# Four fused layers on eight cores: the left branch of the recurrent block ahead of its gates, and the carry inside a decay

## The chip, the cores and the metric

The kernel runs on the eight cores of one Trainium2 chip, without any exchange between them. A core has five engines with queues of their own: TensorE (PE, with its weight loads as PEld), VectorE (DVE), ScalarE (ACT), GpSimd (POOL) and SyncE (SP), which here only issues transfers. They wait for each other on semaphores. The metric is the device time of one launch in microseconds, that of the slowest core; lower is better.

## The reference

The input is x of 4 sequences x 256 positions x 256 features. Four layers follow, each with a sum to its input and a layer norm behind it: a Griffin-like block with a gated recurrence, a ternary feed-forward, a retention layer with 16 heads, and a sum over eight factors. The change lies in the first layer:

```python
xn = rmsnorm(x, norm1_w)
left = gelu(xn @ left_W + left_b)
right = rg_lru(causal_depthwise_conv(xn @ right_W + right_b, conv_w, conv_b), ...)
x1 = left * right @ out_W + out_b + x
...
# rg_lru(x):
r = sigmoid(x @ ga_W + ga_b)
i = sigmoid(x @ gx_W + gx_b)
log_a = -8.0 * softplus(a_param) * r
a = exp(log_a)
b = sqrt(-expm1(2.0 * log_a)) * (i * x)
h[t] = a[t] * h[t - 1] + b[t]          # as an associative scan over positions
```

## The kernel before

Each core owns one half (128 positions) of one sequence. Since the recurrence and the retention look back, a core also computes the half before its own, called PAST (h = 0), beside OWN (h = 1). A core with the first half of a sequence gets the same data twice and an input `carry` of 0; the others get a `carry` of 1. The kernel is written by hand: the order of the code of an engine is the order of its queue, and every wait is written out.

In the first layer the features lie on the partitions, in two chunks of 128 (`NC`), and the positions along the columns. A tile of one half is so 128x256: two chunks of 128 columns. TensorE's results go to seven banks that are handed out in the order of the list `FILLS`; `filled` counts the results, `drained` the evictions of each bank. The stages that the change touches, with their names:

- `xT0`, `xT1`: TensorE turns the normed input of the two halves. VectorE evicts the first into `x0T`, ScalarE the second.
- `right0`, `right1`: products with `w_right`, evicted into `right` with the bias (VectorE for the past, ScalarE for the own half). VectorE runs the convolution over four taps into `conv`.
- `ga`, `gx` of each half: products of `conv` with `w_gates`. ScalarE makes `r_gate` by a sigmoid, `tanh_y` from it with `half_decay`, and `i_x` by a sigmoid. Exp is in effect taken by a tanh: VectorE adds one (`one_tanh`) and takes the reciprocal (`w_rec`), GpSimd makes `decay` = 2 `w_rec` - 1.
- `i_x` times `conv` on GpSimd, then `lru_b` = `w_rec` times `i_x` (GpSimd for the past, VectorE for the own half), then `b_of` on VectorE with `sqrt_t`, ScalarE's square root of `tanh_y`.
- `scan` on VectorE; its result overwrites `conv`. The own scan starts from the past's last column times `carry`, which VectorE puts into `sp`.
- `left`: product with `w_left` for both halves at once behind the gates, gelu on ScalarE behind the square roots. `lru_out` on VectorE multiplies `left` and the scan into `lru_h`.
- `out0`, `out1`: TensorE opens the two banks with the bias and x0 as soon as `w_out` and the bias row have landed, runs warm-ups, and then multiplies `lru_h` by `w_out`. ScalarE takes sums of squares, GpSimd a power, VectorE the norm.
- GpSimd also adds x0 and a bias into `x0b` (in the profile `x_and_bias`), which TensorE needs behind the norm.

Warm-ups are products of `ones` into a bank that nobody reads (`unread`), whose numbers stand in the table `WARM`. A float32 product shows as two records in the profile, so two warm-ups are four. ScalarE loads another table (`ACT_TABLE_LOAD`) when the function changes to one of another set; the kernel puts such loads ahead by activations of one column into `scratch`. SyncE issues the loads in one order from the start: x, `w_right`, `w_left`, `w_gates`, the bias, `w_up`, `w_out`, and on.

Of the kernel before, what the change touches and what calls it, by code (L numbers as in the profile page):

```python
# [14 lines left out]
B, S, D = 4, 256, 256  # L15
P = 128
CORES = 8
PAST, OWN = 0, 1
# [38 lines left out]

FILLS = ["xT0", "right0", "xT1", "right1", "ga0", "gx0", "ga1", "gx1", "left", "out0", "out1", "x1T0", "x1T1"]
FILLS += ["absum0", "up1_0", "up2_0", "up1_1", "up2_1", "absum1", "up1_2", "up2_2", "down0", "down1", "x2T0", "x2T1", "absum2"]
# [3 lines left out]

WARM = {"start": 4, "xT0": 1, "xT1": 2, "conv0": 1, "conv1": 0, "scan": 3, "x1": 3, "x2": 3, "x2T": 0, "x3": 1}
NUMBER = {name: n for n, name in enumerate(FILLS)}
# [38 lines left out]
def build(nc, x_dram, row_dram, wide_dram, early_dram, table_dram, w_dram, out_dram):  # L104
# [4 lines left out]
    with ctx:  # L109
# [33 lines left out]
        stats, mv, var_eps = sb("stats", [P, 5, 6]), sb("mv", [P, 5, 2]), sb("var_eps", [P, 4])  # L143
        sp = sb("sp", [P, 9, 2])
        half_decay = sb("half_decay", [P, 2])
# [23 lines left out]
        with ExitStack() as retention:  # L169
# [16 lines left out]
            ("conv", "r_gate", "tanh_y", "one_tanh", "w_rec", "decay", "i_x", "lru_b", "lru_h", "sqrt_t"))  # L186
        left = sb("left", [P, NC, S])

# [39 lines left out]
        lr_ready = [sem("past_lr_ready"), sem("own_lr_ready")]  # L228
        start_ready = sem("carried_start_ready")

# [95 lines left out]
        def _(pe):  # L326
# [48 lines left out]
            turn("xT1", x0n[:, 1])  # L375
            warm_up(WARM["xT1"])
            right_product(1, open_bank("right1"))


            pe.wait_ge(loaded["gates"], 16)  # L380
            for h in range(NH):
                outs = [open_bank(f"{name}{h}") for name in ("ga", "gx")]
                warm_up(WARM[f"conv{h}"])
                pe.wait_ge(conv_ready, NC * (h + 1))
                for n, out in enumerate(outs):
                    for m in range(NC):
                        for k in range(NC):
                            last = add(out[:, m * P:(m + 1) * P], w_gates[:, n, k, m * P:(m + 1) * P], conv[:, h, k, :],
                                       start=(m + k == 0), stop=(k == NC - 1))
                    last.then_inc(filled, 1)  # L390


            out = open_bank("left")
            pe.wait_ge(loaded["left"], 16)
            for m in range(NC):
                for k in range(NC):
                    last = add(out[:, m * S:(m + 1) * S], w_left[:, k, m * P:(m + 1) * P], x0T[:, k, :], start=(m + k == 0),
                               stop=(k == NC - 1))
            last.then_inc(filled, 1)

# [282 lines left out]
        def _(e):  # L683
# [45 lines left out]
            e.wait_ge(softplus_act, 2)  # L729
            A(sp[:, 2, :], sp[:, 1, :], ACT.Ln, bias=1.0).then_inc(softplus_act, 1)  # L730
            wait_filled(e, "xT1")
            for c in range(NC):
                last = A(halves(x0T, OWN)[:, c, :], bank("xT1")[:, c * P:(c + 1) * P], ACT.Copy, scale=v("norm1_w", c))
            drains(last, "xT1")
            by_chunk(right[:, OWN, :, 3:], "right1", ACT.Identity, "right_b", P)

            A(scratch[:, 1:2], eps_ln[:, :], ACT.Sigmoid)
# [11 lines left out]
            for h in range(NH):  # L749
                A(sqrt_t[:, h], tanh_y[:, h], ACT.Sqrt).then_inc(sqrt_ready, 1)  # L750
            by_chunk(left, "left", ACT.Gelu, "left_b", S)

# [124 lines left out]
        def _(e):  # L877
# [82 lines left out]
            def scan(h, start):  # L960

                e.wait_ge(b_step, h + 1)
                e.wait_ge(a_ready, h + 1)
                for m in range(NC):
                    V.tensor_tensor_scan(conv[:, h, m, :], decay[:, h, m, :], lru_b[:, h, m, :], start[m], ALU.mult, ALU.add)\
                        .then_inc(scan_step, 1)

            def lru_out(h):
                e.wait_ge(scan_step, NC * (h + 1))
                TT(lru_h[:, h], halves(left, h), conv[:, h], ALU.mult).then_inc(lr_ready[h], 1)  # L970

# [17 lines left out]

            e.wait_ge(scan_step, NC)  # L990
            TS(sp[:, 8, :], conv[:, PAST, :, P - 1], carry, None, ALU.mult).then_inc(start_ready, 1)
            wait_drained(e, "left")
            lru_out(PAST)
            e.wait_ge(start_ready, 1)
            scan(OWN, [sp[:, 8, m:m + 1] for m in range(NC)])
            lru_out(OWN)
# [171 lines left out]
        def _(e):  # L1168
# [71 lines left out]
            add_factor(0)  # L1240
            e.wait_ge(conv_ready, NC * NH)
            e.wait_ge(down_b_loaded, 16)
            plus(x0b[:, :, :], x0[:, :, :], x5_sum[:, None, :].to_broadcast([P, NH, D])).then_inc(x0b_ready, 1)

            for h in range(NH):
                e.wait_ge(conv_ready, NC * (h + 1))
                wait_drained(e, f"gx{h}")
                TT(i_x[:, h], i_x[:, h], conv[:, h], ALU.mult).then_inc(ix_ready, 1)
                e.wait_ge(rec_ready, h + 1)
                TS(decay[:, h], w_rec[:, h], 2.0, -1.0, ALU.mult, ALU.add).then_inc(a_ready, 1)  # L1250
                if h == PAST:
                    e.wait_ge(ix_ready, 1)
# [112 lines left out]
```

## Time and profile before

| what | value |
|---|---|
| time, median of 3 runs (lowest to highest) | 86.41 us (85.83 to 88.15) |
| time of the profiled execution | 85.79 us |
| its span on the slowest core, core 1 | 84.0 us |
| spans of the eight cores | 82.3 to 84.0 us |
| mean granted clock of TensorE, core 1 / the others | 0.971 / 0.981 to 0.989 |
| busy share on core 1: TensorE, VectorE, ScalarE, GpSimd | 85%, 66%, 63%, 32% |

The span is the time from a core's first instruction to its last; the execution has some time around it. The granted clock is a share of the full 2.4 GHz. Busy shares of single engines don't say what bounds a kernel whose stages hand work from one engine to the next; for that the waits of a stage are read.

### The profile page before, as it was taken

What the parts mean: (1) busy time and instruction counts of PE and PEld (TensorE: products, weight loads), DVE (VectorE), ACT (ScalarE), POOL (GpSimd) and SP (SyncE); (2) the same over time, 40 slices, a digit from 0 to 9 for tenths busy, and PEclk for the clock granted to TensorE, in tenths of its full rate; (3) what the DMA queues carried; (4) which work ended last, traced back from release to release, by engine and by line L of the source; (5) the groups of instructions that cost most, each with busy time, mean ns of one, the idle gap of its engine ahead of it and who ended that gap; (6) DMA issues with size and microseconds to landing.
All of it is one profiled execution on the core that took longest, in us unless ns stands there. A gap on an engine that the chain in (4) does not pass through costs nothing.

```text
span 84.0 us, 1442 instructions; the slowest of 8 cores (82.3 to 84.0 us)
## 1 busy us (share of the span) xinstructions
PE 71.6 (85%) x498; PEld 60.9 (72%) x498; DVE 55.1 (66%) x126; ACT 52.7 (63%) x106; POOL 26.7 (32%) x54
## 2 busy tenths in 40 slices
PE   4956996999999899999988999969799985998700
PEld 3726895977767599999965999949476774886500
DVE  0051759799976999976865979985757449440170
ACT  4591239899988996855968699960461883332310
POOL 7086400936037700003089040300750674000000
PEclk9997599999999999999999999999999999999996
DMA  0979999999999999953500616161007080000001
GB/s 20 178 169 289 305 298 284 320 377 363 318 330 347 351 322 293 278 179 38 95 0 0 103 21 91 34 91 34 8 11 114 1 128 0 0 0 8 0 0 62
DMA packets 3833, 12.31 MB, mean 147 GB/s; under 512 B 433, under 2 KB 1074, under 8 KB 3314
## 3 DMA queue, kind: packets, MB, share of 16 engines
q1 hardware_dynamic: 2594, 10.04, 37.4%
q0 software_dynamic: 1088, 2.10, 15.7%
q10 hardware_dynamic: 144, 0.08, 0.4%
q8 instruction: 4, 0.07, 0.3%
q14 instruction: 3, 0.02, 0.2%
HBM read 12.08 MB, written 0.13 MB: 145 GB/s over the span
## 4 chain that ended last, share of the span: by engine, by line
PE 54%; DVE 22%; ACT 7%; DMA 6%; issue 5%; POOL 2%; SPq 1%; DVEq 0%
PE bank L337 45%; DMA w_right<-weights_in 6%; PE unread L354 4%; DVE hidden L1090 4%; PE bank L343 3%; DVE w_up_lo L976 2%; DVE hidden_lo L1021 2%; DVE probs L1133 2%; DVE conv L940 2%; POOL rs_power L1193 1%; ACT ffn_gate_ternary L772 1%; DVE stats L896 1%; SPq L302 1%; DVE w_qkvg L1037 1%; DVE x_lo L1017 1%
## 5 line engine op out<-in xcount | busy, mean ns | idle before, releaser
L354 PE MATMUL unread<-ones 128*128 128x256 f32 x36 | 11.5, 456 | 1.1 <-POOL ones L1176 1.1
L1206 POOL DMA_DIRECT2D factors<-weights_in x7 | 6.3, 894 | 19.1 <-DMA factors<-weights_in 19.1
L354 PEld LDWEIGHTS unread<-ones 128*128 128x128 f32 x36 | 7.9, 235 | 2.3 <-POOL ones L1176 1.1
L337 PE MATMUL bank<-w_qkvg,x3T 128*128 128x256 f32 (+1 forms) x20 | 5.9, 426 | 0.6 <-ACT x3T L824 0.6
L767 ACT ACTIVATE hidden_hi<-hidden 128x512 fp32r<-128x512 f32 x7 | 4.4, 632 | 2.1 <-DVE hidden L1050 1.2
L1021 DVE TENSOR_TENSOR hidden_lo<-hidden,hidden_hi 128x512 fp32r<-128x512 f32 x7 | 4.8, 686 | 0.4 <-ACT hidden_hi L767 0.2
L337 PE MATMUL bank<-conv,w_gates 128*128 128x128 f32 x32 | 4.0, 277 | 0.8 <-DVE conv L940 0.8
L1193 POOL TENSOR_TENSOR rs_power<-ssq,neg_half 128x1 f32<-128x1 f32 x4 | 2.4, 606 | 6.9 <-ACT squares_out L696 6.8
L337 PEld LDWEIGHTS bank<-w_qkvg,x3T 128*128 128x128 f32 x20 | 3.5, 190 | 1.5 <-issue 1.3
L337 PEld LDWEIGHTS bank<-conv,w_gates 128*128 128x128 f32 x32 | 3.8, 192 | 1.0 <-issue 1.0
L337 PE MATMUL bank<-x_hi,w_up_hi 128*128 128x256 f32 x24 | 3.7, 296 | 0.3 <-DVE x_lo L1017 0.3
L976 DVE TENSOR_TENSOR w_up_lo<-w_up_raw,w_up_hi 128x768 fp32r<-128x768 f32 x3 | 4.0, 1351 | 0.0
L337 PE MATMUL bank<-ffn_down_ternary,hidden_lo 128*128 128x256 f32 x16 | 3.2, 291 | 0.7 <-DVE hidden_lo L1021 0.7
L337 PEld LDWEIGHTS bank<-x_hi,w_up_hi 128*128 128x128 f32 x24 | 3.1, 188 | 1.0 <-DVE x_lo L1017 0.5
L337 PEld LDWEIGHTS bank<-x0T,w_right 128*128 128x128 f32 x16 | 2.7, 245 | 1.3 <-DMA w_right<-weights_in 1.1
L1133 DVE TENSOR_TENSOR probs<-bank,tables 128x512 f32<-128x512 f32 x4 | 2.6, 683 | 1.5 <-PE bank L337 1.5
L952 DVE RECIPROCAL w_rec<-one_tanh 128x256 f32<-128x256 f32 x2 | 3.5, 1753 | 0.1
L916 DVE TENSOR_SCALAR x1n<-x,rs_power 128x256 f32<-128x256 f32 x2 | 0.7, 360 | 4.3 <-POOL rs_power L1193 4.3
L778 ACT ACTIVATE act_out<-bank,early 128x256 f32<-128x256 f32 x6 | 2.5, 472 | 1.6 <-PE bank L337 1.4
L1090 DVE SCALAR_TENSOR_TENSOR hidden<-bank,qc,act_out 128x512 f32<-128x512 f32 x4 | 3.0, 750 | 0.8 <-ACT act_out L806 0.6
L337 PE MATMUL bank<-x0T,w_right 128*128 128x128 f32 x16 | 2.9, 336 | 0.7 <-DMA w_right<-weights_in 0.7
L1187 POOL TENSOR_SCALAR var_eps<-mv 128x1 f32<-128x1 f32 x4 | 0.9, 226 | 8.0 <-DVE mv L898 8.0
(205 smaller groups left out, 206.3 us busy)
## 6 DMA issues: line engine op xcount, KB each, us to landing
factors<-weights_in POOLq DMA_DIRECT2D x8, 256.0 KB, 4.1
w_up_raw<-weights_in SPq DMA_DIRECT2D x2, 768.0 KB, 10.4
ffn_up_raw<-weights_in SPq DMA_DIRECT2D x1, 1024.0 KB, 15.5
ffn_gate_raw<-weights_in SPq DMA_DIRECT2D x1, 1024.0 KB, 18.5
ffn_down_raw<-weights_in SPq DMA_DIRECT2D x1, 1024.0 KB, 22.3
w_qkvg<-weights_in SPq DMA_DIRECT2D x1, 1024.0 KB, 25.3
tables<-tables_in SPq DMA_DIRECT2D x1, 838.0 KB, 28.0
w_down_raw<-weights_in SPq DMA_DIRECT2D x1, 768.0 KB, 19.6
```

The costliest lines, as they stand in the source:

```text
L337: return mm(out, stationary, moving, start=start, stop=stop, skip_group_check=True)
L343: last = nc.tensor.transpose(out[:, c * P:(c + 1) * P], source[:, c * P:(c + 1) * P], ident)
L354: mm(unread[:, 0:S], ones[:, 0:P], ones[:, :], start=True, stop=True)
L767: A(hid_h[:, 2 * j:2 * j + 2, :], hid[:, j % 2], ACT.Copy).then_inc(hid_h_ready, 1)
L778: last = A(act_out[:, j % 2, m, :], bank(f"up1_{j}")[:, m * S:(m + 1) * S], ACT.Gelu, bias=v("up1_b", 2 * j + m))
L952: V.reciprocal(w_rec[:, h], one_tanh[:, h]).then_inc(rec_ready, 1)
L976: TT(w_up_l[:, k, cols], w_up_raw[:, k, cols], w_up_h[:, k, cols].bitcast(fp32), ALU.subtract).then_inc(up_lo_dve, 1)
L1021: TT(hid_l[:, 2 * j:2 * j + 2, :], hid[:, j % 2], hid_h[:, 2 * j:2 * j + 2, :].bitcast(fp32), ALU.subtract).then_inc(hid_l_ready, 1)
L1090: drains(STT(out=hid[:, j % 2], in0=chunks(bank(f"fgate_{j}")[:, :]), scalar=qc[:, :], in1=act_out[:, j % 2], op0=ALU.mult, op1=ALU.mult), ...
L1133: drains(TT(probs[:, j, :].rearrange("p (g s) -> p g s", s=P), bank(f"scores{j}")[:, :].rearrange("p (g s) -> p g s", s=P), table("causal" ...
L1193: TT(rs_power[:, i:i + 1], base, neg_half[:, :], ALU.pow).then_inc(powers_ready, 1)
L1206: e.dma_start(factors[:, :], w_dram[:, at:at + 2 * D], accum_op=ALU.add).then_inc(loaded["factors"], 16)
```

## The change

Five things change.

- The left product is made for each half by itself, `left0` between the turn of `xT1` and `right1`, `left1` behind `right1`, both ahead of the gates. The two warm-ups ahead of `right1` and the one ahead of the first gates go. `left` is laid out by halves.
- ScalarE takes the gelu of `left0` ahead of the eviction of `right1` and that of `left1` behind it, ahead of the sigmoid table. A load of the gelu table comes ahead of `x0T`. Behind the square roots the two gelus of 256 columns go, and a one-column gelu stays, which loads the table.
- GpSimd adds x0 and the bias not ahead of the first `i_x` times `conv` but behind it.
- The carry is no longer multiplied into the start of the own scan by VectorE. GpSimd multiplies the first column of the own decay by `carry` instead, and the own scan starts from the past's last column itself.
- The own scan so waits for one step more of `a_ready`, and `lru_out` of the past for the eviction of `left1`.

```diff
-WARM = {"start": 4, "xT0": 1, "xT1": 2, "conv0": 1, "conv1": 0, "scan": 3, "x1": 3, "x2": 3, "x2T": 0, "x3": 1}
+WARM = {"start": 4, "xT0": 1, "scan": 3, "x1": 3, "x2": 3, "x2T": 0, "x3": 1}
...
             turn("xT1", x0n[:, 1])
-            warm_up(WARM["xT1"])
+
+            def left_product(h, out):
+                for m in range(NC):
+                    for k in range(NC):
+                        last = add(out[:, m * P:(m + 1) * P], w_left[:, k, m * P:(m + 1) * P], halves(x0T, h)[:, k, :],
+                                   start=(m + k == 0), stop=(k == NC - 1))
+                last.then_inc(filled, 1)
+
+            pe.wait_ge(loaded["left"], 16)
+            left_product(PAST, open_bank("left0"))
             right_product(1, open_bank("right1"))
+            left_product(OWN, open_bank("left1"))
...
             A(sp[:, 2, :], sp[:, 1, :], ACT.Ln, bias=1.0).then_inc(softplus_act, 1)
+            A(scratch[:, 2:3], eps_ln[:, :], ACT.Gelu)
...
+            by_chunk(left[:, PAST], "left0", ACT.Gelu, "left_b", P)
             by_chunk(right[:, OWN, :, 3:], "right1", ACT.Identity, "right_b", P)
-
+            by_chunk(left[:, OWN], "left1", ACT.Gelu, "left_b", P)
             A(scratch[:, 1:2], eps_ln[:, :], ACT.Sigmoid)
...
-            by_chunk(left, "left", ACT.Gelu, "left_b", S)
+            A(scratch[:, 2:3], eps_ln[:, :], ACT.Gelu)
...
-                e.wait_ge(a_ready, h + 1)
+                e.wait_ge(a_ready, 2 * h + 1)
...
-            e.wait_ge(scan_step, NC)
-            TS(sp[:, 8, :], conv[:, PAST, :, P - 1], carry, None, ALU.mult).then_inc(start_ready, 1)
-            wait_drained(e, "left")
+            wait_drained(e, "left1")
             lru_out(PAST)
-            e.wait_ge(start_ready, 1)
-            scan(OWN, [sp[:, 8, m:m + 1] for m in range(NC)])
+            scan(OWN, [conv[:, PAST, m, P - 1:P] for m in range(NC)])
...
-            e.wait_ge(conv_ready, NC * NH)
-            e.wait_ge(down_b_loaded, 16)
-            plus(x0b[:, :, :], x0[:, :, :], x5_sum[:, None, :].to_broadcast([P, NH, D])).then_inc(x0b_ready, 1)
...
                 TT(i_x[:, h], i_x[:, h], conv[:, h], ALU.mult).then_inc(ix_ready, 1)
+                if h == PAST:
+                    e.wait_ge(down_b_loaded, 16)
+                    plus(x0b[:, :, :], x0[:, :, :], x5_sum[:, None, :].to_broadcast([P, NH, D])).then_inc(x0b_ready, 1)
                 e.wait_ge(rec_ready, h + 1)
                 TS(decay[:, h], w_rec[:, h], 2.0, -1.0, ALU.mult, ALU.add).then_inc(a_ready, 1)
+                if h == OWN:
+                    e.wait_ge(a_ready, NH)
+                    TS(decay[:, OWN, :, 0], decay[:, OWN, :, 0], carry, None, ALU.mult).then_inc(a_ready, 1)
```

On TensorE, from the turn of `xT1` to the own gates, there stood before (a row that waits is the first of its group; `unread<-ones` are warm-ups):

```order
L343 MATMUL bank2<-early,x1n 128x128
L354 MATMUL unread<-ones 128x256 x2
L337 MATMUL bank3<-x0T,w_right 128x128 [waits drained2]
L337 MATMUL bank3<-x0T,w_right 128x128 x3
L354 MATMUL unread<-ones 128x256 [waits gates_loaded]
L337 MATMUL bank4<-conv,w_gates 128x128 [waits conv_ready]
L337 MATMUL bank4<-conv,w_gates 128x128 x3
L337 MATMUL bank5<-conv,w_gates 128x128 x4
```

and now there stands:

```order
L342 MATMUL bank2<-early,x1n 128x128
L336 MATMUL bank3<-x0T,w_left 128x128 [waits left_loaded]
L336 MATMUL bank3<-x0T,w_left 128x128 x3
L336 MATMUL bank4<-x0T,w_right 128x128 [waits drained2]
L336 MATMUL bank4<-x0T,w_right 128x128 x3
L336 MATMUL bank5<-x0T,w_left 128x128 x4
L336 MATMUL bank6<-conv,w_gates 128x128 [waits conv_ready,drained0,gates_loaded]
L336 MATMUL bank6<-conv,w_gates 128x128 x3
L336 MATMUL bank0<-conv,w_gates 128x128 x4
```

The product of the past stands in the place of the two warm-ups, that of the own half in the place of the single one, with four matmuls of 128 columns each.

On ScalarE, from the eviction of `xT1` to the first sigmoids, there stood before:

```order
L733 ACTIVATE x0T<-bank2,early 128x128 [waits filled]
L733 ACTIVATE x0T<-bank2,early 128x128
L712 ACTIVATE right<-bank3,early 128x128 [waits filled]
L712 ACTIVATE right<-bank3,early 128x128
L737 ACT_TABLE_LOAD
L737 ACTIVATE scratch<-eps_ln 128x1
L712 ACTIVATE r_gate<-bank4,early 128x128 [waits filled]
```

and now:

```order
L730 ACT_TABLE_LOAD
L730 ACTIVATE scratch<-eps_ln 128x1
L733 ACTIVATE x0T<-bank2,early 128x128 [waits filled]
L733 ACTIVATE x0T<-bank2,early 128x128
L711 ACTIVATE left<-bank3,early 128x128 [waits filled]
L711 ACTIVATE left<-bank3,early 128x128
L711 ACTIVATE right<-bank4,early 128x128 [waits filled]
L711 ACTIVATE right<-bank4,early 128x128
L711 ACTIVATE left<-bank5,early 128x128 [waits filled]
L711 ACTIVATE left<-bank5,early 128x128
L738 ACT_TABLE_LOAD
L738 ACTIVATE scratch<-eps_ln 128x1
```

Two pairs of gelus and a table load are new ahead of the load of the sigmoid table.

On GpSimd, in the gates' stage, there stood before:

```order
L1173 TENSOR_TENSOR x0_and_bias<-x0,x5_sum 128x512 [waits down_b_loaded,conv_ready]
L1248 TENSOR_TENSOR i_x<-i_x,conv 128x256 [waits drained5,conv_ready]
L1250 TENSOR_SCALAR decay<-w_rec 128x256 [waits rec_ready]
L1253 TENSOR_TENSOR lru_b<-w_rec,i_x 128x256 [waits ix_ready]
L1248 TENSOR_TENSOR i_x<-i_x,conv 128x256 [waits drained0,conv_ready]
L1250 TENSOR_SCALAR decay<-w_rec 128x256 [waits rec_ready]
```

and now:

```order
L1242 TENSOR_TENSOR i_x<-i_x,conv 128x256 [waits drained0,conv_ready]
L1171 TENSOR_TENSOR x0_and_bias<-x0,x5_sum 128x512 [waits down_b_loaded]
L1247 TENSOR_SCALAR decay<-w_rec 128x256 [waits rec_ready]
L1253 TENSOR_TENSOR lru_b<-w_rec,i_x 128x256 [waits ix_ready]
L1242 TENSOR_TENSOR i_x<-i_x,conv 128x256 [waits drained2,conv_ready]
L1247 TENSOR_SCALAR decay<-w_rec 128x256 [waits rec_ready]
L1250 TENSOR_SCALAR decay<-decay,early 128x2 [waits a_ready]
```

The sum of x0 and the bias has moved behind the first `i_x`, whose wait is for ScalarE's eviction of `gx0`, and the multiplication of two columns by `carry` is new at the end.

## Rows read from the trace of the kernel before

**Rows 1.** List of cores: span and mean granted TensorE clock.

```profile
core 1: 84.0 us, clock 0.971
core 2: 83.4 us, clock 0.982
```

**Rows 2.** The page, TensorE's granted clock in 40 slices of 2.1 us.

```profile
PEclk9997599999999999999999999999999999999996
```

**Rows 3.** Chain of waits, core 1: start us, us, what.

```profile
22.61 1.15 PE bank L337 x4
```

**Rows 4.** Timeline of core 1, GpSimd (POOL) and VectorE (DVE): start us, us, instruction.

```profile
14.77 1.26 POOL L1173 TENSOR_TENSOR x_and_bias<-x,x_sum 128x512 f32<-128x512 f32 x1 [4.14 <-DVE conv L940]
15.25 0.93 DVE L950 TENSOR_SCALAR one_tanh<-tanh_y 128x256 f32<-128x256 f32 x1 [0.57 <-ACT tanh_y L746]
16.00 0.77 POOL L1248 TENSOR_TENSOR i_x<-i_x,conv 128x256 f32<-128x256 f32 x1
17.88 0.23 DVE L950 TENSOR_SCALAR one_tanh<-tanh_y 128x256 f32<-128x256 f32 x1
18.06 0.40 POOL L1250 TENSOR_SCALAR decay<-w_rec 128x256 f32<-128x256 f32 x1 [1.29 <-DVE w_rec L952]
18.15 1.75 DVE L952 RECIPROCAL w_rec<-one_tanh 128x256 f32<-128x256 f32 x1
19.12 0.72 POOL L1248 TENSOR_TENSOR i_x<-i_x,conv 128x256 f32<-128x256 f32 x1
22.01 0.22 DVE L991 TENSOR_SCALAR sp<-conv,early 128x2 f32<-128x2 f32 x1
22.14 0.42 DVE L970 TENSOR_TENSOR lru_h<-left,conv 128x256 f32<-128x256 f32 x1
```

**Rows 5.** Timeline of core 1, TensorE, 8 to 20 us.

```profile
8.97 1.91 PE L354 MATMUL unread<-ones 128*128 128x256 f32 x4
10.68 1.12 PE L337 MATMUL bank<-x0T,w_right 128*128 128x128 f32 x8
11.63 0.60 PE L354 MATMUL unread<-ones 128*128 128x256 f32 x2
16.68 1.89 PE L337 MATMUL bank<-x0T,w_left 128*128 128x256 f32 x8
18.50 0.69 PE L337 MATMUL bank<-rows,ones 1*128 1x256 f32 x2
```

**Rows 6.** Timeline of core 1, issues of two transfers.

```profile
2.10 0.44 SPq L299 DMA_DIRECT2D w_left<-weights_in  x1
...
4.76 0.74 SPq L299 DMA_DIRECT2D w_out<-weights_in  x1
```

**Rows 7.** Transfers of core 1: queue, size, us from issue to landing.

```profile
w_left<-weights_in SPq DMA_DIRECT2D x1, 256.0 KB, 6.0
w_out<-weights_in SPq DMA_DIRECT2D x1, 256.0 KB, 13.1
```

**Rows 8.** Timeline of core 1, ScalarE, 9 to 16 us.

```profile
9.22 0.63 ACT L733 ACTIVATE x0T<-bank,early 128x128 f32<-128x128 f32 x2 [2.53 <-PE bank L343]
...
11.84 0.63 ACT L712 ACTIVATE right<-bank,early 128x128 f32<-128x128 f32 x2 [1.99 <-PE bank L337]
12.48 1.28 ACT L737 ACT_TABLE_LOAD   x1
...
15.12 0.60 ACT L712 ACTIVATE i_x<-bank,early 128x128 f32<-128x128 f32 x2
```

**Rows 9.** Timeline of core 1, GpSimd and VectorE at the low part of `w_up`.

```profile
26.25 1.82 POOL L1257 TENSOR_TENSOR w_up_lo<-w_up_raw,w_up_hi 128x768 fp32r<-128x768 f32 x1
...
26.72 2.17 DVE L976 TENSOR_TENSOR w_up_lo<-w_up_raw,w_up_hi 128x768 fp32r<-128x768 f32 x1
```

**Rows 10.** Timeline of core 2, opening of the out banks and `lru_h` of the past.

```profile
18.21 0.69 PE L337 MATMUL bank<-rows,ones 1*128 1x256 f32 x2 [0.62 <-DMA w_out<-weights_in]
...
21.15 0.42 DVE L970 TENSOR_TENSOR lru_h<-left,conv 128x256 f32<-128x256 f32 x1
```

More of the change, by code:

```diff
@@ L55 @@
 PARTS = 2
-FILLS = ["xT0", "right0", "xT1", "right1", "ga0", "gx0", "ga1", "gx1", "left", "out0", "out1", "x1T0", "x1T1"]
+FILLS = ["xT0", "right0", "xT1", "left0", "right1", "left1", "ga0", "gx0", "ga1", "gx1", "out0", "out1", "x1T0", "x1T1"]
 FILLS += ["absum0", "up1_0", "up2_0", "up1_1", "up2_1", "absum1", "up1_2", "up2_2", "down0", "down1", "x2T0", "x2T1", "absum2"]
@@ L143, in build @@
         stats, mv, var_eps = sb("stats", [P, 5, 6]), sb("mv", [P, 5, 2]), sb("var_eps", [P, 4])
-        sp = sb("sp", [P, 9, 2])
+        sp = sb("sp", [P, 8, 2])
         half_decay = sb("half_decay", [P, 2])
@@ L186, in build @@
             ("conv", "r_gate", "tanh_y", "one_tanh", "w_rec", "decay", "i_x", "lru_b", "lru_h", "sqrt_t"))
-        left = sb("left", [P, NC, S])
+        left = sb("left", [P, NH, NC, P])
         with ExitStack() as late:
@@ L228, in build @@
         lr_ready = [sem("past_lr_ready"), sem("own_lr_ready")]
-        start_ready = sem("carried_start_ready")
         up_hi, up_lo_pool, up_lo_dve = [sem(f"up{k}_hi") for k in range(NC)], sem("up_lo_pool"), sem("up_lo_dve")
@@ L382, in _ @@
                 outs = [open_bank(f"{name}{h}") for name in ("ga", "gx")]
-                warm_up(WARM[f"conv{h}"])
                 pe.wait_ge(conv_ready, NC * (h + 1))
@@ L390, in _ @@
                     last.then_inc(filled, 1)
[L393 to L399, printed above, removed]
             pe.wait_ge(loaded["out"], 16)
@@ L969, in lru_out @@
                 e.wait_ge(scan_step, NC * (h + 1))
-                TT(lru_h[:, h], halves(left, h), conv[:, h], ALU.mult).then_inc(lr_ready[h], 1)
+                TT(lru_h[:, h], left[:, h], conv[:, h], ALU.mult).then_inc(lr_ready[h], 1)
             def up_lo(k, part):
```

## The prediction

> **What bounds the kernel now.** The profiled execution took 85.79 us, 0.6 us below the median of 86.41. I read the list of cores first: core 1 sets the time, at 84.0 us and a clock of 0.971, ahead of core 2 at 83.4 and 0.982 [rows 1]; 1.8 us of the execution lie around its span. A difference found inside the span is added to 85.79 for this execution, and to 86.41 for the median. The page's line of TensorE's clock shows what sets core 1 apart: two slices at 0.7 and 0.5, the fourth and fifth of 40 [rows 2]. So core 1 is the one to be followed, and core 2 says what happens without that loss.
>
> The chain of waits on core 1 runs through the stretch that the change touches: TensorE's product for `right1`, its eviction on ScalarE, the convolution on VectorE, then TensorE's gates, left product, opening of the two out banks and warm-ups, and the product with `w_out` at 22.61 [rows 3]. The chain names TensorE there, but the two ends are nearly tied: the timeline has `lru_h` of the past ending at 22.14 + 0.42 = 22.56 [rows 4]. Whatever comes later on VectorE there comes later at the end, and whatever TensorE saves there is worth nothing unless VectorE is earlier as well. Behind this point the work is serial (product, sum of squares, power, norm, turn, up products), and I see nothing that would take up a delay.
>
> **The start of the left product: 0.** After the turn of `xT1` two warm-ups of 256 columns stand; now four matmuls of 128 columns with `w_left` stand there, the same 512 columns. On core 1 the warm-ups start at 8.97 and `right1` at 10.68 [rows 5], and at the clock of that stretch the same number of columns takes the same 1.7 us. `w_left` landed at 2.10 + 6.0 = 8.1 [rows 6, 7], ahead of 8.97, so the new wait is not seen, by 0.9 us. The gelu of `left0` on ScalarE fits between the end of `x0T` (9.22 + 0.63 = 9.85) and the eviction of `right1` at 11.84 [rows 8]: two activations of 128 columns take about what `right` takes, 0.63. The new table load for gelu (1.28, as that at 12.48, plus a small activation of 0.1 to 0.2) lies in the 2.53 us that ScalarE idles before `x0T` [rows 8]. Both are free, and the cover left is 1.4 and 1.0 us.
>
> **Left product and gelu of the own half: +0.94.** These are not free. The product stands where the one warm-up stood (11.63) and, as long as `right1` (1.12), ends at 12.75; its gelu takes 0.63, from about 12.78 to 13.41 [rows 5, 8]. The load of the sigmoid table, which started at 12.48, starts at 13.42: +0.94. Everything on ScalarE up to the last table change moves with it: the first `i_x`, at 15.12 now, starts at 16.06. TensorE's gates also start a microsecond later than they could, but ScalarE comes for them later still. The own half's gates wait for its convolution in both kernels.
>
> **x0 plus bias moved: -0.70, and +0.48 back.** Now the sum (1.26) starts at 14.77 and VectorE's `one_tanh` at 15.25 takes 0.93; the same instruction takes 0.23 at 17.88, with GpSimd idle [rows 4]. It ended at 16.18, 0.15 after the sum did. A second pair shows the same: the `w_up_lo` of VectorE that starts at 26.72 takes 2.17 and ends at 28.89, 0.8 after GpSimd's ends at 28.07 [rows 9]. I read it so: a VectorE instruction of this kind that is due while GpSimd works is held until GpSimd's ends. So the first `one_tanh` gains 0.70, and the first reciprocal starts only 0.24 late and ends at 18.2.
> Then the order on GpSimd: `i_x` of the past waits for ScalarE's `i_x`, which ends at 15.72 + 0.94 = 16.66, runs to about 17.45, and the sum runs 17.45 to 18.70. The reciprocal is 1.75 long [rows 4], but only its last 0.75 us are left for a sum of 1.26. The second `one_tanh` is due at 18.12 and is held until 18.70 + 0.15 = 18.85, where without the hold it would end at 18.36: +0.48. The second reciprocal starts at 18.87 against 18.15: +0.72.
> The Trainium skill (GPSIMD Engine Reference, Key points) says that GpSimd shares its memory interfaces with VectorE and that contention is with VectorE instructions of a 2-port mode or with two SBUF inputs. A reciprocal is neither, so by the rule the sum is free inside one; the trace agrees [rows 4], where `i_x` takes 0.77 beside the first reciprocal and 0.72 at 19.12 beside the second. By the rule alone, with the sum wholly inside the reciprocal, the second `one_tanh` would pay nothing and the time would be 86.6.
>
> **Is i_x in time?** GpSimd now does decay, `lru_b` and the second `i_x` behind the sum. From decay to `i_x` took 19.12 - 18.06 = 1.06, and `i_x` takes 0.72 [rows 4]: 18.70 + 1.06 + 0.72 = 20.5, and VectorE's `lru_b` of the own half, which needs it, is due at 20.6 behind the second reciprocal. It is just in time. If the hold did not exist, this wait would be next: VectorE would be ready at 20.1 and wait until 20.5, and the +0.48 would shrink only to about +0.27.
>
> **The carry: -0.13 and +0.10.** VectorE's multiplication `sp` at 22.01 goes, and `lru_h` takes its place instead of starting at 22.14 [rows 4]: -0.13. On GpSimd a multiplication of 128x2 comes behind the second decay and a wait for it. It is done before 21.6, over a microsecond ahead of the own scan, but it can hold VectorE's first `b` step as above. No row has it there; its bounds are 0 and the 0.40 that a whole decay takes [rows 4]. I take +0.10, since it has two columns where decay has 256, and part of it runs beside `lru_b`.
>
> **Left product and gelu taken from behind the square roots: 0.** TensorE loses four matmuls between gates and the out banks. On core 1 it could then start the banks before 18.50 [rows 5], but VectorE decides. On ScalarE the gelu table load stays where it was, and the two gelus of 256 columns gone from behind it about offset the later sigmoids, so `w_up_hi` starts as before.
>
> **The sum on core 1**: 0.94 - 0.70 + 0.48 - 0.13 + 0.10 = +0.69. Span 84.7, profiled execution 86.5, median **87.1 us**, 0.8% slower. The lower bound is 0.94 - 0.70 + 0.27 - 0.13 = +0.38, the upper one 0.94 - 0.70 + 0.48 - 0.13 + 0.40 = +0.99: 86.8 to 87.4 for this case.
>
> **Rivals.** (a) *The shift is hidden behind the landing of w_out.* On core 2 TensorE idled 0.62 us until `w_out` landed and opened the banks at 18.21. Core 1 needs 22.61 - 18.50 = 4.11 us from the opening to the product, so core 2 is ready at 22.3, while its `lru_h` ends at 21.15 + 0.42 = 21.57 [rows 3, 5, 10]. There VectorE has 0.75 us to spare, and +0.8 (0.1 more than on core 1, since the first left product delays `right1` a little at full clock) costs 0.1. If the timed executions are decided by such a core rather than by one that lost clock, the median is 86.5. For it: a lost clock looks like chance; against it: the median stands above the profiled execution, in which a core lost clock.
> (b) *Faster.* TensorE, not VectorE, is what is late on core 1, and the hold and the gelu cost less than I read. With the left product out of the way TensorE opens the banks when `w_out` is there, 4.76 + 13.1 = 17.9 [rows 6, 7], 0.64 ahead of 18.50: 85.8. That landing is also the most that can be gained. Against it: the VectorE sum would have to come out at -0.6 instead of +0.7.
> (c) *Slower: TensorE loses its clock in a new gap.* After the change it idles on core 1 from the end of the gates, 16.7 [rows 5], to the landing of `w_out`, 17.9, and again from the end of the warm-ups (17.9 + 4.1 = 22.0) to `lru_h` at 23.2. Core 1 has already shown a fall to the 1.2 GHz level after a sparse stretch: 0.7 and 0.5 of the clock in two slices of 2.1 us, (0.3 + 0.5) x 2.1 = 1.7 us of TensorE time [rows 2]. Behind the second gap all of it lies on the path: 86.41 + 0.69 + 1.7 = 88.8. Behind the first gap part is covered: 22.0 + 1.7 = 23.7 against 22.61, +1.1, or 87.5. It decides from the point where a gap lets the clock fall on any one of eight cores. Against it: each gap is about 1.2 us long on core 1, with dense work on both sides of it.
> The Trainium skill (TensorE: Matmul & The Clock Gate, What's actually happening) says that the throttled state is the default and that activity releases it; by that rule each new gap is a risk, and it gives this rival its chance, not its price.
>
> **Chances.** The forecast 0.54; (a) 0.18; (b) 0.10; (c) 0.12, half of it at each price; 0.06 for what I don't see. The range reaches from (b) to a little short of the far price of (c): 85.7 to 88.2. A change of 2% (1.7 us) is about what a measurement of this kernel can tell from none: faster by more than that 0.04, within it 0.85, slower 0.11, from (c)'s far price and the unseen.
>
> **What the new profile would show.** Right: the first `r_gate` on ScalarE 2.0 to 2.2 us behind the end of the product with `w_left` of the own half; the first `one_tanh` at 0.23 and the second near 0.7; the reciprocals 2.4 us apart instead of 1.94; TensorE idle ahead of `w_out` and of the product with `lru_h`, the latter released by VectorE. Wrong: a second `one_tanh` of 0.23; `lru_b` of the own half waiting for GpSimd; a clock digit under 9 between 16 and 30 us; or a core whose banks open long before `w_out`'s old landing.

## The result

The change made the kernel **2.8% slower**: 88.9 us in the median of four runs (88.4 to 93.2) against 86.2 us in four runs of the kernel before on the same chip, a ratio of 1.028 with a 95% interval of 1.024 to 1.032. The prediction was 87.1 us with a range to 88.2. The profiled execution took 89.05 us. Medians and ranges are over all executions, but ratios and their intervals leave out the slow ones (one die apart from the other, or over 1.5% above the fastest), which leaves only three of ten in experiment 5, four of eleven in 7 and five of twelve in 8. The list of cores:

```profile
core 0: 87.3 us, clock 0.946
core 1: 84.5 us, clock 0.987
core 2: 85.5 us, clock 0.961
core 3: 85.1 us, clock 0.960
core 4: 84.7 us, clock 0.962
core 5: 85.5 us, clock 0.961
core 6: 86.0 us, clock 0.960
core 7: 85.5 us, clock 0.946
```

In [rows 1] two cores stood at 0.971 and 0.982; now seven of eight are at 0.946 to 0.962, and the one that isn't, core 1, is the shortest. Core 1 therefore shows what the change does behind the gates with the clock kept, and the others show what comes on top. The page of core 0, which sets the time, has TensorE busy and its granted clock:

```profile
PE   4949999739999889999998899968989996699700
PEclk9999999995558999999999999999999999999995
```

The page of core 1 and that of core 2 have these lines of the clock:

```profile
PEclk9999999999999999999999999999999999999995
```

```profile
PEclk9999999999965999999999999999999999999975
```

A fall to the lower level (0.5) of nearly 7 us stands on core 0 from about 20 us on, a shorter one on core 2 at about 25 us, none on core 1. The kernel before had no fall between 12 us and the end of the work on any core; the one in [rows 2] is from 7 to 11 us.

**The start.** The spans also hold a slow start that isn't the change's doing. The first product with `w_right` on core 0, then on core 7:

```profile
7.67 2.05 PE L336 MATMUL bank<-x0T,w_right 128*128 128x128 f32 x8
```

```profile
6.88 1.16 PE L336 MATMUL bank<-x0T,w_right 128*128 128x128 f32 x8 [0.48 <-DMA w_right<-weights_in]
```

Cores 0, 1, 2, 3, 5 and 6 took 2.04 to 2.08 us for it and cores 4 and 7 took 1.16, though the record of the granted clock says 1.00 there. The gates start at 12.57 to 13.18 on those six, at 11.75 on core 4 and at 11.04 on core 7. The same slow start stands on one to five cores in experiments 1, 3, 4, 5, 6 and 8, on five of them in experiment 8, which isn't slower than the kernel before, and on none in experiment 2, which is. So it doesn't make the loss, but absolute times and spans of two cores can be compared only where both started alike; elsewhere the distance from one instruction to another is what counts.

**What TensorE did ahead of each fall.** Core 0, TensorE's timeline from 12 us on (a row's bracket is the idle time before it and what ended it; `unread` are the warm-ups ahead of the product with `w_out`):

```profile
12.73 4.13 PE L336 MATMUL bank<-conv,w_gates 128*128 128x128 f32 x32
18.97 0.67 PE L336 MATMUL bank<-rows,ones 1*128 1x256 f32 x2 [2.12 <-DMA w_out<-weights_in]
...
20.73 1.22 PE L336 MATMUL bank<-rows,ones 1*128 1x256 f32 x2
...
23.11 2.77 PE L353 MATMUL unread<-ones 128*128 128x256 f32 x6
25.67 2.38 PE L336 MATMUL bank<-w_out,lru_h 128*128 128x256 f32 x8
```

The same stretch on core 1, which kept its clock:

```profile
17.37 0.69 PE L336 MATMUL bank<-rows,ones 1*128 1x256 f32 x2 [0.48 <-DMA w_out<-weights_in]
...
20.02 1.46 PE L353 MATMUL unread<-ones 128*128 128x256 f32 x6
23.28 2.36 PE L336 MATMUL bank<-w_out,lru_h 128*128 128x256 f32 x8 [1.81 <-DVE lru_h L971]
```

And core 2, which lost it behind the second idle stretch:

```profile
17.37 0.69 PE L336 MATMUL bank<-rows,ones 1*128 1x256 f32 x2 [0.24 <-DMA w_out<-weights_in]
...
23.52 3.31 PE L336 MATMUL bank<-w_out,lru_h 128*128 128x256 f32 x8 [2.05 <-DVE lru_h L971]
```

There are two new idle stretches. **Gap 1** lies between the gates and the landing of `w_out`, where the left product stood in [rows 5]. **Gap 2** lies between the warm-ups and `lru_h`. Cores 0, 3, 4 and 7 idled 1.5 to 2.1 us in gap 1 and lost the clock behind it; cores 2, 5 and 6 idled 2.0 to 2.4 us in gap 2 and lost it there. Core 1 had 0.5 and 1.8 us and lost nothing. What core 0's loss cost can be read against core 1, since `lru_h` of the past is ready at 23.20 and 23.23 on the two: the product starts at 25.67 against 23.28, 2.4 us later. The landing at 18.7 is not the reason, since 18.97 + 4.11 = 23.08 would have been in time at full clock. The clock by windows on core 0 (window, its length, busy us of PE, PEld, DVE, ACT and POOL, granted clock, DMA share, GB/s):

```profile
20.00:26.00 6.00, 6.00 (x15) 4.43 (x15) 5.12 (x11) 3.28 (x5) 1.53 (x3) 0.50 0.98 312
26.00:27.00 1.00, 1.00 (x4) 0.79 (x4) 0.00 (x0) 0.00 (x0) 0.00 (x0) 0.67 1.03 293
27.00:30.00 3.00, 3.00 (x15) 2.26 (x13) 0.72 (x2) 2.78 (x8) 1.39 (x3) 1.00 1.00 335
```

TensorE was busy without a break from 20 to 26 us, at half speed; the low stretch as a whole runs from 19.8 to 26.7. The chain of waits on core 0 (start us, us, what):

```profile
4.70 14.00 DMA w_out<-weights_in
18.70 0.27 issue
18.97 4.34 PE bank L336 x12
23.31 2.56 PE unread L353 x6
```

In [rows 3] TensorE and VectorE were nearly tied here. Now the transfer and the slow TensorE carry the chain of this stage, and VectorE isn't in it.

**The terms of my sum**, on core 1, which answers to [rows 4] and [rows 8]:

```profile
12.78 0.63 ACT L711 ACTIVATE left<-bank,early 128x128 f32<-128x128 f32 x2 [0.27 <-PE bank L336]
13.42 1.28 ACT L738 ACT_TABLE_LOAD   x1
...
14.82 0.61 ACT L711 ACTIVATE r_gate<-bank,early 128x128 f32<-128x128 f32 x2
...
16.19 0.29 DVE L951 TENSOR_SCALAR one_tanh<-tanh_y 128x256 f32<-128x256 f32 x1 [1.47 <-ACT tanh_y L747]
16.52 1.75 DVE L953 RECIPROCAL w_rec<-one_tanh 128x256 f32<-128x256 f32 x1
...
17.51 1.25 POOL L1171 TENSOR_TENSOR x_and_bias<-x,x_sum 128x512 f32<-128x512 f32 x1
...
18.19 0.73 DVE L951 TENSOR_SCALAR one_tanh<-tanh_y 128x256 f32<-128x256 f32 x1
...
18.95 1.75 DVE L953 RECIPROCAL w_rec<-one_tanh 128x256 f32<-128x256 f32 x1
...
21.30 0.60 POOL L1250 TENSOR_SCALAR decay<-decay,early 128x2 f32<-128x2 f32 x1
21.39 0.41 DVE L959 SCALAR_TENSOR_TENSOR lru_b<-sqrt_t,lru_b 128x256 f32<-128x256 f32 x1
...
22.81 0.42 DVE L971 TENSOR_TENSOR lru_h<-left,conv 128x256 f32<-128x256 f32 x1
```

The sigmoid table starts at 13.42 (12.48 in [rows 8]), +0.94. The first `one_tanh` takes 0.29 (0.93), -0.64. The second takes 0.73 and ends at 18.92, 0.16 behind the sum of x0 and the bias, and the reciprocals are 2.43 apart (1.94), +0.49. From the second reciprocal to `lru_h` are 3.86 us (3.99), -0.13. Together +0.66; `lru_h` is at 22.81 against 22.14, **+0.67** where the sum said +0.69. These are absolute times of two executions, and they can be set side by side because core 1 came about equally late out of its start in both, through the fall at 7 to 11 us before and through the slow start now, which is luck. Taken as a distance the first term holds as well: from ScalarE's `x0T` to the first `r_gate` it is 3.92 or 3.93 us on the seven cores before that had their clock, and 4.81 or 4.82 on the cores of the changed kernel that had it by then (0, 3, 4 and 7), so +0.90. So two thirds of a microsecond of the 2.7 are the sum, and about 2 are left, which experiment 1 puts down to the clock.

### The profile page after: what moved, and what is told of

It reads as the page before. It is cut to its first block, busy times and chain, and to the rows that moved or that the text cites. A ratio compares the mean times of both kernels' runs of the same rounds, so it can differ in the third digit from the quotient of the medians.

```text
span 87.3 us, 1450 instructions; the slowest of 8 cores (84.5 to 87.3 us)
## 1 busy us (share of the span) xinstructions
PE 73.3 (84%) x500; PEld 62.0 (71%) x500; DVE 54.7 (63%) x125; ACT 54.7 (63%) x111; POOL 27.1 (31%) x55
## 4 chain that ended last, share of the span: by engine, by line
PE 38%; DVE 24%; DMA 16%; ACT 7%; issue 6%; SPq 4%; POOL 2%; DVEq 0%
PE bank L336 32%; DMA w_out<-weights_in 16%; DVE w_up_lo L977 4%; DVE hidden L1088 3%; PE unread L353 3%; SPq L298 3%; PE bank L342 3%; DVE hidden_lo L1019 2%; DVE probs L1131 2%; DVE ffn_up_raw L1026 2%; DVE w_down_lo L1040 2%; ACT ffn_up_ternary L773 1%; POOL rs_power L1191 1%; DVE x_lo L1015 1%; ACT ffn_gate_ternary L773 1%
## 5 line engine op out<-in xcount | busy, mean ns | idle before, releaser
L336 PE MATMUL bank<-rows,ones 1*128 1x256 f32 x4 | 1.9, 561 | 2.1 <-DMA w_out<-weights_in 2.1
L336 PE MATMUL bank<-x,early 128*128 128x256 f32 x8 | 3.5, 534 | 0.0
L981 DVE SCALAR_TENSOR_TENSOR x1n<-bank,rs_power,wide_rows 128x256 f32<-128x256 f32 x2 | 1.0, 484 | 4.0 <-POOL rs_power L1191 4.0
```

The lines of the kernel that those rows point to most:

```text
L336: return mm(out, stationary, moving, start=start, stop=stop, skip_group_check=True)
```

## The experiments

Two sets ran, each beside the kernel before on the same chip: 86.4 us (14 runs) beside the first four kernels, 86.1 us (35 runs) beside the other four. So medians of the two sets are compared by what each is above its own kernel before.

**1. Products put back in gap 1.** Changed kernel with four warm-ups of 256 columns where the left product stood:

```diff
                     last.then_inc(filled, 1)
+            warm_up(4)
             pe.wait_ge(loaded["out"], 16)
```

> The changed kernel with four warm-ups of 256 columns between the gates and the opening of the out banks, where the left product stood before. Theory A (the excess over the 0.7 us of my sum is a clock that falls behind TensorE's new idle stretches): TensorE is busy there as before, the clock stays up, core clocks come back to about 0.98, the first lru_h stays where it is in the changed kernel (22.8 on its core 1), and the time is 86.7 to 87.1 us, 0.7 above before. Theory B (the excess comes from ScalarE and VectorE being later, the clock only looks low because TensorE waits): the time stays at 88.5 to 89.

Measured: **86.6 us** (86.45 to 86.71), ratio 1.006 (1.004 to 1.008). Core 1:

```profile
15.31 1.89 PE L353 MATMUL unread<-ones 128*128 128x256 f32 x8
17.30 0.69 PE L336 MATMUL bank<-rows,ones 1*128 1x256 f32 x2
...
21.88 2.36 PE L336 MATMUL bank<-w_out,lru_h 128*128 128x256 f32 x8 [0.48 <-DVE lru_h L972]
```

Gap 1 is at most 0.4 us on all cores, gap 2 at most 0.65, and no core's clock falls before the end of the work (0.979 to 0.996), not on core 3 either, which had the slow start (2.05 us for the first product with `w_right`). From the first `r_gate` to `lru_h` it is 7.99 us, as in the changed kernel (22.81 - 14.82). Products whose result nobody reads bring the loss from 2.8% down to 0.6%, about 1.9 of 2.4 us by the ratios, while the sum stays: 0.6% of 86.4 is 0.5 us. Gap 2 is closed by the same edit: the warm-ups keep the banks from opening until 1.9 us behind the gates, so everything up to the product with `lru_h` lies closer to it. Since the three other engines do what they did in the changed kernel, this is the main evidence that the loss is the clock and not ScalarE, VectorE or GpSimd.

**2. The left branch alone.** Kernel before with only the left part of the diff (the first four hunks shown ahead of the prediction, the short gelu, and the wait for `left1`); `x0b` and the carry as before.

```diff
+            left_product(PAST, open_bank("left0"))
             right_product(1, open_bank("right1"))
+            left_product(OWN, open_bank("left1"))
...
-            by_chunk(left, "left", ACT.Gelu, "left_b", S)
+            A(scratch[:, 2:3], eps_ln[:, :], ACT.Gelu)
```

> The kernel before with the left product and its gelu moved ahead, and nothing else: no fill, x0 plus bias and the carry as before. Theory A: the stretch between gates and out banks is empty, so the clock falls on most cores; VectorE is only 0.3 late, so the wait ahead of the w_out product is shorter by 0.35 than in the changed kernel; 87.7 to 88.7 us with core clocks around 0.96. Theory B: VectorE is 0.3 us late, 86.5.

Measured: **87.86 us** (87.47 to 88.14), ratio 1.021 (1.017 to 1.024). Seven cores lose the clock behind a gap 1 of 1.2 to 2.3 us; core 5, with 1.1, doesn't. Core 6:

```profile
17.47 0.79 PE L337 MATMUL bank<-rows,ones 1*128 1x256 f32 x2 [2.28 <-DMA w_out<-weights_in]
...
21.94 2.77 PE L354 MATMUL unread<-ones 128*128 128x256 f32 x6
24.50 2.03 PE L337 MATMUL bank<-w_out,lru_h 128*128 128x256 f32 x8
```

On core 1 `lru_h` comes 7.62 us behind `r_gate` against 8.26 before, so VectorE's part of this edit is only 0.94 - 0.64 = +0.30. By experiment 1 the rest of its 1.5 us is the clock: the product with `w_out` starts 2.0 to 3.3 us behind the end of `lru_h` on cores 1, 3, 4, 6 and 7.

**3. The other two parts alone.** Kernel before with `x0b` behind the first `i_x` and the carry in the decay, the left branch untouched:

```diff
+                if h == PAST:
+                    e.wait_ge(down_b_loaded, 16)
+                    plus(x0b[:, :, :], x0[:, :, :], x5_sum[:, None, :].to_broadcast([P, NH, D])).then_inc(x0b_ready, 1)
...
+                if h == OWN:
+                    e.wait_ge(a_ready, NH)
+                    TS(decay[:, OWN, :, 0], decay[:, OWN, :, 0], carry, None, ALU.mult).then_inc(a_ready, 1)
```

> The kernel before with the two other parts of the change: x0 plus bias behind the first i_x, the carry folded into the own decay; the left branch stays behind the gates. By the hold: first one_tanh 0.23 to 0.29, second held to 0.6 to 0.7, second reciprocal 0.1 to 0.2 us earlier than before, lru_h of the past 0.3 earlier; the opening of the banks covers that on all cores but those that lost clock early. Time 85.9 to 86.3, the same as before within 0.3%; clocks as before.

Measured: 85.66 us (85.41 to 86.25), ratio 0.995 (0.989 to 1.0004), a little under what I expected: no loss, perhaps a small gain. No core falls in the stretch of the gates or behind it. On core 1 the two `one_tanh` take 0.29 and 0.62 and the reciprocals are 2.44 apart; `lru_h` comes 8.18 us behind `r_gate` (8.26 before). The loss is not in these two parts.

**4. x0b back in its old place**, on top of experiment 1:

```diff
+            e.wait_ge(conv_ready, NC * NH)
+            e.wait_ge(down_b_loaded, 16)
+            plus(x0b[:, :, :], x0[:, :, :], x5_sum[:, None, :].to_broadcast([P, NH, D])).then_inc(x0b_ready, 1)
             for h in range(NH):
```

> As fill4, and x0 plus bias back ahead of the first i_x on GpSimd. If a VectorE instruction is held only while a GpSimd one runs, the sum now ends at about 16.0, before the first one_tanh is due at 16.2, so both one_tanh take 0.23 to 0.29, the reciprocals are 1.94 apart, the first lru_h comes 0.5 us earlier than in fill4, and the time is 0.2 to 0.5 us below fill4: 86.2 to 86.7. If GpSimd's sum slows the first one_tanh wherever it stands, no gain over fill4.

Measured: 86.49 us (85.88 to 88.46), ratio 1.0005 (0.996 to 1.005). The time can't be told from that of experiment 1, and core 7, the slowest at 84.2 us, lost its clock at 19.6 us after only 0.69 us of idling in gap 1. The trace can tell the two apart. Core 1:

```profile
12.65 1.26 POOL L1172 TENSOR_TENSOR x_and_bias<-x,x_sum 128x512 f32<-128x512 f32 x1 [3.18 <-DVE conv L942]
12.67 0.61 ACT L712 ACTIVATE r_gate<-bank,early 128x128 f32<-128x128 f32 x2
...
14.04 0.29 DVE L952 TENSOR_SCALAR one_tanh<-tanh_y 128x256 f32<-128x256 f32 x1 [1.48 <-ACT tanh_y L748]
...
16.04 0.23 DVE L952 TENSOR_SCALAR one_tanh<-tanh_y 128x256 f32<-128x256 f32 x1
```

Neither `one_tanh` is held, and `lru_h` comes 7.49 us behind `r_gate` instead of 7.99: -0.50. With the sigmoids 0.94 later, GpSimd's sum ends (13.91) before VectorE's `one_tanh` is due, in the old place. Moving `x0b` was the remedy of a hold that moving the left branch had already removed, and it made a new one.

**5. Gap 2 by itself, on the filled kernel.** Experiment 1 without the three warm-ups ahead of `w_out`:

```diff
-WARM = {"start": 4, "xT0": 1, "scan": 3, "x1": 3, "x2": 3, "x2T": 0, "x3": 1}
+WARM = {"start": 4, "xT0": 1, "scan": 0, "x1": 3, "x2": 3, "x2T": 0, "x3": 1}
```

> fill4 with the three warm-ups ahead of the w_out product taken out. The stretch behind the gates stays filled, VectorE and ScalarE do the same as in fill4, and TensorE now idles 1.7 to 2.0 us ahead of the w_out product on every core (0.5 to 0.65 in fill4 plus 1.3). Theory A (an idle stretch of about two microseconds lets the clock fall, wherever it lies): digits of 5 to 7 behind 23 us on most cores, 87.7 to 88.8 us. Theory B (only the wait for the landing of w_out matters, or the warm-ups cost time themselves): the clock stays, 86.6 us as fill4 or less.

Measured: **87.32 us** (nine of ten runs 85.9 to 87.6, one 92.3), 1.2 us above the kernel before, where experiment 1 is 0.2 above. The ratio, 1.008 (1.002 to 1.014), doesn't tell this kernel from experiment 1; that nine of ten executions took 87.06 us or more, and all four of experiment 1 at most 86.71, does. Seven cores lose the clock in or behind a gap 2 of 1.6 to 1.9 us; core 5, with 0.8 in gap 1 and 1.1 in gap 2, doesn't. Core 6:

```profile
21.62 3.78 PE L336 MATMUL bank<-w_out,lru_h 128*128 128x256 f32 x8 [1.93 <-DVE lru_h L972]
```

and core 5:

```profile
21.38 2.36 PE L336 MATMUL bank<-w_out,lru_h 128*128 128x256 f32 x8 [1.11 <-DVE lru_h L972]
```

The product takes 3.78 instead of 2.36. Three warm-ups less, with nothing else changed, make the fall. Its price in the median is about 1.0 us (1.2 - 0.2), less than I expected, and in the execution of 85.92 us none shows, though every core's clock stood at 0.943 to 0.977 there. The length of the gap can't be all: on core 6 the gap begins at 19.69 and the clock falls at 19.8, with nearly all of the idling still to come; on cores 2 and 3 it falls inside the gap, on the other four 0.2 to 0.9 us behind its end.

**6. The same on the kernel before:**

```diff
-WARM = {"start": 4, "xT0": 1, "xT1": 2, "conv0": 1, "conv1": 0, "scan": 3, "x1": 3, "x2": 3, "x2T": 0, "x3": 1}
+WARM = {"start": 4, "xT0": 1, "xT1": 2, "conv0": 1, "conv1": 0, "scan": 0, "x1": 3, "x2": 3, "x2T": 0, "x3": 1}
```

> The kernel before without its three warm-ups ahead of the w_out product: TensorE idles 0.4 to 0.7 us ahead of the out banks as before and 0.9 to 1.3 ahead of the product, nothing else changes. It gives the size of gap that the clock bears. Theory A by size: at most one or two of eight cores fall, 86.2 to 87.5 us. If any gap over 1 us lets it fall: most cores, 87.5 to 88.5.

Measured: 86.3 us (86.0 to 86.7), ratio 1.003 (1.000 to 1.007). The gaps are 0.8 to 1.3 us here, and four of eight cores fall (2, 4, 5 and 6, with gaps of 0.96 to 1.30 us), where I had expected one or two. Core 2 idled as long as core 3, which doesn't fall. Core 2, then core 3:

```profile
20.93 3.60 PE L337 MATMUL bank<-w_out,lru_h 128*128 128x256 f32 x8 [1.30 <-DVE lru_h L970]
```

```profile
22.85 2.36 PE L337 MATMUL bank<-w_out,lru_h 128*128 128x256 f32 x8 [1.29 <-DVE lru_h L970]
```

The cores that fell were about 2 us ahead of the slowest at this point (the product starts at 20.93 there and at 22.85 on core 3), so the fall costs the kernel next to nothing.

**7. Half of the fill.** Changed kernel with `warm_up(2)` in the place of experiment 1's four:

```diff
+            warm_up(2)
             pe.wait_ge(loaded["out"], 16)
```

> The changed kernel with two warm-ups behind the gates in place of four: each gap shrinks by 0.87 us, to 1.0 to 1.2 us. Theory A by size: fewer cores fall than the seven of eight of the changed kernel, two or three, and with one fallen core the slowest core still pays, 87 to 88.3 us, between fill4 (86.6) and the changed kernel (88.9).

Measured: **87.67 us** (86.2 to 89.0), 1.6 above its kernel before, between the changed kernel (2.7) and experiment 1 (0.2). The ratio is 1.008 (1.003 to 1.013). Gap 1 is 1.11, 1.13 and 1.26 us on cores 2, 6 and 0, which keep the clock, and 1.40 to 1.74 on the five that lose it (I had expected two or three). Cores 0 and 3:

```profile
17.64 0.69 PE L336 MATMUL bank<-rows,ones 1*128 1x256 f32 x2 [1.26 <-DMA w_out<-weights_in]
```

```profile
17.57 0.66 PE L336 MATMUL bank<-rows,ones 1*128 1x256 f32 x2 [1.46 <-DMA w_out<-weights_in]
```

The spans are 82.7 to 83.1 us on the former and 84.2 to 86.1 on the latter, and no core had the slow start. Within one execution of one kernel, the length of the gap and the loss go together.

**8. What the runs pointed to.** Kernel before, with the carry in the decay, `x0b` in two halves (one in the old place, one behind the first `i_x`), `w_out` and the bias row loaded ahead of `w_up`, and two warm-ups instead of three:

```diff
+            load(w_out[:, :, :], "out")
+            e.dma_start(rows[:, :], row_dram).then_inc(rows_loaded, 16)
             at = WIDE_ROWS["down_b"] * D
...
-            plus(x0b[:, :, :], x0[:, :, :], x5_sum[:, None, :].to_broadcast([P, NH, D])).then_inc(x0b_ready, 1)
+            plus(x0b[:, PAST], x0[:, PAST], x5_sum[:, :]).then_inc(x0b_ready, 1)
...
+                if h == PAST:
+                    plus(x0b[:, OWN], x0[:, OWN], x5_sum[:, :]).then_inc(x0b_ready, 1)
```

> A version built on the kernel before: left branch behind the gates, carry in the decay, x0 plus bias in two halves of 256 columns (one at the old place, where it ends before the first one_tanh needs VectorE, one behind the first i_x, inside the reciprocal), w_out loaded ahead of w_up, and two scan warm-ups in place of three. By the hold both one_tanh take 0.23 to 0.4, lru_h of the past comes 0.6 to 0.75 us earlier than before, the banks open without waiting for w_out, and TensorE is ready 0.4 earlier: 85.3 to 85.9 us, 0.5 to 1% faster than before and a little faster than the version with the whole sum moved (85.7).

Measured: **85.92 us** (84.63 to 86.31) against 86.10, ratio 0.992 (0.987 to 0.996). By the medians over all executions the gain is 0.2%, and the interval overlaps that of experiment 3. So a gain over the kernel before isn't firmly shown, and none over experiment 3. TensorE no longer waits for `w_out`, gap 2 is 0.4 us on every core, and no clock falls. The `one_tanh` take 0.39 and 0.29 on core 1. But `lru_h`, which I expected 0.6 to 0.75 us sooner than before, comes only 0.08 sooner, as in experiment 3 (8.18 us behind `r_gate`), since it now waits for something else:

```profile
21.88 0.43 DVE L969 TENSOR_TENSOR lru_h<-left,conv 128x256 f32<-128x256 f32 x1 [0.43 <-ACT left L711]
```

The gelu behind the square roots is next in line once VectorE is 0.4 us earlier. The early left branch together with the split `x0b` and filled gaps wasn't tried.

## Why the prediction was wrong

- **Start, table load, gelu of the past: right.** `left0`, its gelu and the gelu table cost nothing on the path: from `x0T` to `right` on ScalarE it is 1.87 or 1.88 us before and after, where TensorE had its clock. The first `one_tanh` waits 1.47 us for ScalarE instead of 0.57 [rows 4], and that increase is the own half's term: +0.94 in the sum, +0.90 measured.
- **The holds: right, and shown.** The second `one_tanh` took 0.73 (0.71 foreseen), and in experiment 4 both holds go. By the rule of the Trainium skill (GPSIMD Engine Reference, Key points) a sum inside the reciprocal is free. The trace agrees: the reciprocal took 1.75 beside the sum, as in [rows 4]. But the sum ran 0.5 us past its end, and that part is what cost. What I didn't see is that the later sigmoids alone remove the first hold, so the move of `x0b` was worth +0.50 and not 0.48 - 0.70.
- **The carry: -0.13 right, +0.10 wrong.** GpSimd's column of 128x2 takes 0.60, but VectorE's `b` step beside it takes 0.41 as before (0.41 in the kernel before too). Nothing is held.
- **"Left product and gelu taken from behind the square roots: 0": the step that failed.** The four matmuls were priced by when the banks could open, where they are worth nothing indeed. They were also what kept TensorE busy until `w_out` landed. Taken away alone (experiment 2), they leave 1.1 to 2.3 us of idling, and putting the same number of columns back (experiment 1) brings the loss from 2.8% to 0.6%.
- **Rival (c) was what happened, with a chance of 0.12 that was far too low.** Its mechanism and both gaps are as measured. That its far price of 88.8 us meets the 88.9 is luck: it stood for a fall behind gap 2, and the slowest core fell behind gap 1. I had sized gap 1 on core 1 alone, at 1.2 us. That was the one core that had lost clock before, and so came late to its gates and idled least ahead of the banks. Core 2 stood in the rows with 0.62 us of waiting at the banks *behind* a left product of 1.89 us [rows 5, 10]: without the product that is 2.5 us less the delay of the gates. The changed kernel has gap 1 at 1.5 to 2.1 us on four cores. I had also counted "dense work on both sides" against the rival, and it proved to be no protection: on core 0 the gates kept TensorE busy for 4.1 us up to the gap, and behind it TensorE was busy all through the stretch at half clock. The prediction's own sign of being wrong, a clock digit under 9 between 16 and 30 us, stands on seven of eight cores.
- **The two prices of (c) were tied to the wrong gaps.** The price of a fall behind gap 1 is how long the product waits once `lru_h` is there: 0.6 us on core 3 and 1.3 on core 4, around the 1.1 that I had, but 2.4 on core 0 and 2.1 on core 7, where the clock stayed low twice as long. Behind gap 2 it cost 0.8 to 0.9 us (from the end of `lru_h` to the end of the span, 62.0 to 62.2 us on cores 2, 5 and 6 against 61.3 on core 1), where I had 1.7. Since the slowest of eight cores counts, it is core 0, with the slow start and the long fall, that sets the time; core 7, with the long fall alone, has 85.5.
- **Rivals (a) and (b).** (b) didn't occur: with the clock restored (experiment 1) the kernel is 0.4 to 0.8% slower than before. (a) occurred in part: in the kernel before the product started 0.3 to 0.6 us behind the end of `lru_h` on six of eight cores, since TensorE was the later one there, and in experiment 1 it starts 0.05 or 0.06 behind it on all. So on those six that much of the shift is hidden.
- The rule of the Trainium skill that I had set beside (c) (TensorE: Matmul & The Clock Gate, What's actually happening), that the throttled state is the default and activity releases it, agrees with seven of eight cores, whose clock fell around an idle stretch and came back under work. Here that rule should have raised the chance, not only stood beside it.

Open is why a clock that has fallen comes back after 3.4 us on some cores and after 6.8 on others. What the traces show is what TensorE did meanwhile. On core 0 the clock fell at 19.8, ahead of a whole opening of a bank (20.73 to 23.31), and on core 7 at 18.1, ahead of another; on cores 3 and 4 it fell at 20.2, with only the rest of an opening and the warm-ups behind it. The other runs agree: behind the start of the 13 long falls TensorE went on opening banks for 1.9 us at the least, or idled for 1.1, and behind the 18 short ones for 1.8 or 0.6 at the most. No run changes this alone, so it isn't shown to be the cause.

## What to carry to other kernels

Before a product is taken from a place, ask what TensorE does there instead on every core, and not on the slowest alone: a core that has just lost clock is the one whose gaps look smallest. Where a useful product leaves a stretch that ends with a transfer, put products of the same number of columns back in it, and price the move with them. When one part of a change shifts an engine's due times, a remedy for contention in another part has to be priced again at the shifted times.

## What the runs showed of the hardware

- Idle stretches of TensorE between busy ones, behind 12 us in the profiled executions: at 1.0 to 1.3 us the clock fell on some cores and not on others (in experiment 6 with 0.96, 0.99, 1.30 and 1.30 but not with 1.29, 1.30 and 1.30; in experiment 2 with 1.20 but not 1.08; in experiment 7 not with 1.11 to 1.26); from 1.4 us on it fell with each but one, core 1's 1.8 us in the changed kernel; below 0.9 us it fell on one core (0.69, experiment 4, core 7).
- The fall began anywhere from about 0.15 us into the idle stretch (experiments 5 and 6, core 6) to 2.5 us behind its end (experiment 2, core 0).
- After a fall the clock stayed at the lower level for 3.4 us in 18 of 31 cases and for 6.8 us in 13 (two of seven in the changed kernel, five of seven in experiment 2), though in most of them TensorE was busy all the time.
- TensorE's first product with `w_right` took 2.04 to 2.08 us on some cores and 1.13 to 1.16 on others, while the record of the granted clock said 1.00 on both; why isn't known.
- A VectorE `TENSOR_SCALAR` of 128x256 took 0.23 or 0.29 unheld, and up to 0.93 when a GpSimd sum was running. In each of the four kinds of hold it ended 0.15 or 0.16 us behind the sum: 0.93 before, 0.73 in the changed kernel, 0.62 in experiment 3 and 0.39 in experiment 8. A `RECIPROCAL` took 1.75 beside a sum and without one, and a `SCALAR_TENSOR_TENSOR` beside GpSimd's column wasn't held (0.41).
- GpSimd's multiplication of two columns (128x2, one column per chunk) took 0.60 us, more than the 0.40 to 0.44 of a whole decay of 128x256.
